# First maxima spread over more units, group 1 loaded ahead, and scratch laid out as written: a vision layer on one core

## The chip, the cores and the metric

The kernel runs on one core of one Trainium2 chip. The metric is the device time of one execution in microseconds; lower is better.

## The reference, cut to what matters

One layer of a vision transformer for 4 images of 56 x 56 = 3136 patches, width 192, 12 heads of 16, all in float32:

```python
h = patches @ W.T + b + position_embedding            # tokens
n = layernorm(h)
q, k, v = n @ Wq.T + bq, n @ Wk.T + bk, n @ Wv.T + bv
scores = q @ k.T / sqrt(16) + chebyshev_bias(alphas)  # per head, 3136 x 3136
h = h + softmax(scores) @ v
h = h + quantized_ffn(layernorm(h))                   # 192 -> 768 -> 192, exact gelu
```

## The kernel before, in words

Three phases follow each other. **token_phase** makes tokens, layer norm, q, k and v. **attention_phase** works through 4 images x 3 groups of 4 heads. **ffn_phase** first turns and normalizes the context (28 units, with `h` read back), then runs the feed-forward part.

The token phase has 28 units of 448 tokens, 7 for each image. For a unit, TensorE makes the tokens from the patches (`front`, 4 x 2 matmuls), q and k (`qk_ps`, three tiles m of 128 rows), the values (`values`, four sub-tiles), and the transposes of the next unit's normalized tokens (`turn`). VectorE adds the position embedding (`tokens`), takes the statistics, normalizes (`normal`) and subtracts (`remainder`); ScalarE and GpSimd split q and k into three bf16 parts, high, middle and low (`split_hi`, `split_mid`, L590). q and k are float32 to within those three parts: a score is a sum of two matmuls ("sets"), each over 63 or 64 rows that hold three products of 16 rows and rows of the bias. Tiles A (queries) and B (keys) of a group hold them; two heads of a pair lie in rows 0 to 63 and 64 to 127. All goes through scratch in DRAM: `qk_scratch` as [part, row, token], `h_scratch` as [token, width], `v_scratch`.

The bias is a Chebyshev expansion. At the start, before unit 0's transposes, TensorE multiplies `ba_sb` by `br_sb` seven times (L322), each product is split in three (L574, L410, L576, L583) and goes to `g_scratch`; 50 small matmuls (L327) give `neg_const`. The key's functions go from `kb_f` through `kb_b` to `kb_scratch`.

The softmax needs the largest score of each row. For group 0 of image 0 these "first maxima" are made inside the token phase: from unit 14 on, 50 tiles a unit. A tile is one matmul into one of two banks of `s_ps` (L355) and one reduce on VectorE (L471). A unit's 20 slots, written out between its own matmuls, hold 2 and 3 tiles in turn (`slot_tiles`). Each tile waits for its bank through `s_read`, and TensorE and VectorE each work in program order.

SyncE issues nearly all DMAs in order, for unit u: the tile of unit u + 2 (`load`: patches and `pe_sb`), then the stores of `h`, q and k, v of unit u. In units 8 to 13 it also loads A0 and B0 (`load_qk`, 4 DMAs of 196 KB for each product) and their bias rows (`load_bias`, 24 DMAs). At the start of the attention phase it loads A1, B1, the bias rows of groups 1 and 2 and the values V0, V1, then writes the shift rows (`shift_load`), then loads A2 and B2 in group 0. TensorE waits in `first()` for A1, B1 and both groups' bias rows, then makes the first 100 maxima of group 1, then starts group 0. During each group SyncE loads the operands of the group after next, ahead of the seven stores of `ctx`; ScalarE copies a tile of context only when the store of the one before has landed (L822).

Of the kernel before, what the change touches and what calls it, by code (L numbers as in the profile page):

```python
# [8 lines left out]
FP32 = mybir.dt.float32  # L9
# [100 lines left out]
QK_LOADS = 16 * 4 * N_PRODUCTS  # L110


def token_phase(nc, pat, wt, pe, wqk, wv, bias_r, alphas, key_rows, h_d, qk_d, v_d, g_d, kb_d, A0, B0, row_max, neg_const):

    HALF_UNITS = UNITS // 2
    assert UNITS - HALF_UNITS == 2 * TILES and HALF_UNITS % 2 == 0
    PER = CHUNKS * GROUP
    SLOTS = 20  # L120
    K1 = HIDDEN - 128
    with ExitStack() as ctx:
# [3 lines left out]
        def sem(name):  # L126
# [19 lines left out]
        br_sb = sb("br_sb", [DEG * DEG, TOKENS], FP32)  # L146
        ba_sb = sb("ba_sb", [DEG * DEG, DEG * HEADS], FP32)
        g_parts = sb("g_parts", [DEG * HEADS, 3, TOKENS], BF16)
        g_rest = sb("g_rest", [DEG * HEADS, 2, TILE], FP32)
        kb_f = sb("kb_f", [32, TOKENS], FP32)  # L150
        kb_b = sb("kb_b", [32, TOKENS], BF16)
        tile_max = sb("tile_max0", [128, 2, PAIRS, CHUNKS], FP32)
# [6 lines left out]
        wt_in = sem("t_wt_in")  # L159
        consts_in = sem("t_consts_in")  # L160
# [11 lines left out]
            sem("t_" + n) for n in ("xt_ready", "xt_copied", "qk_ready", "hi_done", "rest_done", "mid_done", "lo_done", "v_ready", "v_copied"))  # L172
        h_out = [sem(f"t_h_out{p}") for p in range(2)]
        qk_out = [sem(f"t_qk_out{p}") for p in range(2)]
        v_out = [sem(f"t_v_out{p}") for p in range(2)]
        passed = sem("passed_waits")
        a0_cleared, a0_in, row_set = sem("t_a0_cleared"), sem("t_a0_in"), sem("t_row_set")
        const_ready, const_zero, const_copied = (sem("t_" + n) for n in ("const_ready", "const_zero", "const_copied"))

# [3 lines left out]
        def no_slot(j):  # L183
            pass

        def units(eng, first, body, middle=lambda: None, unrolled=False):


            first()
            for u in (0, 1):  # L190
                body(u, u, True)
            with eng.Fori(1, HALF_UNITS // 2) as t:
                for p in (0, 1):
                    body(2 * t + p, p, True)
            middle()
            if unrolled:
                for it in range(TILES - 1):
                    for p in (0, 1):
                        body(2 * it + (HALF_UNITS + p), p, True, it)
            else:  # L200
                with eng.Fori(0, TILES - 1) as it:
                    for p in (0, 1):
                        body(2 * it + (HALF_UNITS + p), p, True, it)
            body(UNITS - 2, 0, True, TILES - 1)
            body(UNITS - 1, 1, False, TILES - 1)
# [6 lines left out]
        def half(u, p):  # L212

            return (u - p) // 2

        rows = lambda ap: ap.rearrange("(u s p) d -> u p s d", s=SUBS, p=SUB)
        pe_rows, h_rows, v_rows = rows(pe), rows(h_d), rows(v_d)

        @block.sync
        def _(sp):  # L220
            def load(u, p):
                if not isinstance(u, int) or u >= 2:
                    sp.wait_ge(tok_ready, u - 1)
                    sp.wait_ge(h_done, u - 1)
                    sp.sem_inc(passed, 1)
                sp.dma_start(pat_sb[0:PATCH_LEN, p, :], pat["x"][:, bass.ds(u * TILE, TILE)]).then_inc(tile_in[p], 16)
                sp.dma_start(pe_sb[:, p, :, :], pe_rows[bass.ds(u, 1), :, :, :].rearrange("u p s d -> p (u s) d")).then_inc(tile_in[p], 16)

            load(0, 0)
            sp.dma_start(wt_sb[:], wt).then_inc(wt_in, 16)  # L230
            sp.dma_start(ident[:], pat["ident"]).then_inc(consts_in, 16)
            sp.dma_start(wqk_sb[:, 0, :], wqk[0:128, :]).then_inc(consts_in, 16)
            sp.dma_start(wqk_sb[0:K1 + 1, 1, :], wqk[128:HIDDEN + 1, :]).then_inc(consts_in, 16)
            sp.dma_start(wv_sb[:, 0, :], wv[0:128, :]).then_inc(consts_in, 16)
            sp.dma_start(wv_sb[0:K1 + 1, 1, :], wv[128:HIDDEN + 1, :]).then_inc(consts_in, 16)
            sp.dma_start(br_sb[:], bias_r).then_inc(consts_in, 16)
            sp.dma_start(kb_f[:], key_rows).then_inc(consts_in, 16)
# [4 lines left out]
            def store(u, p):  # L242
                hold(sp, passed, h_done, u + 1)
                sp.dma_start(h_rows[bass.ds(u, 1), :, :, :].rearrange("u p s d -> p (u s) d"), h_sb[:, p, :, :]).then_inc(h_out[p], 16)
                for m in range(QK_TILES):
                    hold(sp, passed, lo_done, QK_TILES * u + (m + 1))
                    sp.dma_start(qk_d[:, m * 128:(m + 1) * 128, bass.ds(u * TILE, TILE)].rearrange("s r t -> r s t"),
                                 parts[:, p, m, :, :]).then_inc(qk_out[p], 16)
                hold(sp, passed, v_copied, u + 1)
                sp.dma_start(v_rows[bass.ds(u, 1), :, :, :].rearrange("u p s d -> p (u s) d"),  # L250
                             v_sb[:, p, :, :, :].rearrange("p s h w -> p s (h w)")).then_inc(v_out[p], 16)

            def body(u, p):
                if not isinstance(u, int) or u < UNITS - 2:
                    load(u + 2, p)
                store(u, p)

            def load_scores(n):

                load_qk(sp, A0, B0, qk_d, 0, n // len(PARTS[0]), n % len(PARTS[0]), slice(0, TOKENS), a0_in)  # L260

            def first():
                load(1, 1)
                sp.wait_ge(kb_cast, 1)
                sp.dma_start(kb_d, kb_b[:]).then_inc(consts_out, 16)
                sp.wait_ge(g_done, TILES)
                sp.dma_start(g_d.rearrange("s r t -> r s t"), g_parts[:, :, :]).then_inc(consts_out, 16)

            first()
            body(0, 0)  # L270
            body(1, 1)
            ahead = HALF_UNITS - N_PRODUCTS
            assert TILES <= ahead and ahead % 2 == 0
            with sp.Fori(1, ahead // 2) as t:
                for p in (0, 1):
                    body(2 * t + p, p)
            sp.wait_ge(consts_out, 32)
            for p in range(2):
                sp.wait_ge(qk_out[p], 16 * QK_TILES * ahead // 2)
            for n in range(N_PRODUCTS):  # L280
                load_scores(n)
                body(ahead + n, n % 2)
                if n == 0:
                    load_bias(sp, A0, B0, g_d, kb_d, 0, a0_in)
            with sp.Fori(HALF_UNITS // 2, UNITS // 2 - 1) as t:
                for p in (0, 1):
                    body(2 * t + p, p)
            body(UNITS - 2, 0)
            body(UNITS - 1, 1)
            for p in range(2):  # L290
                sp.wait_ge(h_out[p], 16 * UNITS // 2)
                sp.wait_ge(qk_out[p], 16 * QK_TILES * UNITS // 2)
                sp.wait_ge(v_out[p], 16 * UNITS // 2)

        @block.tensor
        def _(pe_):
            def front(u, p, slot=no_slot):
                pe_.wait_ge(tile_in[p], half(u, p) * 32 + 32)
# [7 lines left out]
                slot(3)  # L306

            def scores_start():
                pe_.wait_ge(a0_cleared, 2)
                pe_.wait_ge(a0_in, QK_LOADS + BIAS_LOADS)  # L310

            pe_.wait_ge(ones_set, 4)
            pe_.wait_ge(wt_in, 16)
            front(0, 0)
            pe_.wait_ge(consts_in, 16 * 7)
            pe_.wait_ge(ba_in, 16 * DEG)
            pe_.wait_ge(q_scaled, 2)

            for t in range(TILES):
                if t >= 2:  # L320
                    pe_.wait_ge(g_left, t - 1)
# [1114 lines left out]
```

## Time and profile before

| | us |
|---|---|
| median of 3 runs (6146.85 to 6152.48) | 6151.28 |
| the profiled execution | 6144.89 |
| its span on the core | 6143.1 |
| TensorE, VectorE, ScalarE busy | 5723.1, 5203.4, 4041.7 |
| first maxima on VectorE (L471, x700) | 410.5 |
| their matmuls on TensorE (L355, x700) | 272.7 |
| q and k stores, 84; A and B loads, 288 | 336 KB, 196 KB each |

Busy times are sums over the span of one profiled execution; "idle before" in a row is the time the engine stood still ahead of the instruction, with what released it. The granted clock is TensorE's, 1.00 for 2.4 GHz and 0.50 for 1.2 GHz. The ends of matmuls are modelled.

### The profile page before, as it was taken

The numbers are of one execution on the slowest core, as the hardware profiler recorded it, in microseconds if no ns is written. First come the engines' busy times: TensorE is split into PE (matmuls) and PEld (weight loads), VectorE is DVE, ScalarE is ACT, GpSimd is POOL, SyncE is SP. The second block draws the span as 40 slices with busy tenths as digits, with TensorE's granted clock in tenths as the row PEclk, the third lists the DMA queues.
The fourth block names the chain that finished last, engine by engine and source line by source line (L and its number), as shares of the span: only waits on it lengthen the run. The fifth ranks groups of instructions, "written<-read, shape, count | busy, mean of one in ns | idle before, by whom it ended". The sixth has DMA issues, their size and how long they took to land. (4 is left out here: it accounts for less than half of the span.)

```text
span 6143.1 us, 131700 instructions
## 1 busy us (share of the span) xinstructions
PE 5723.1 (93%) x44912; PEld 2051.9 (33%) x44912; DVE 5203.4 (85%) x9698; ACT 4041.7 (66%) x4877; POOL 194.9 (3%) x151
## 2 busy tenths in 40 slices
PE   7899867999999999999999999999999999999666
PEld 5322212333333333333333333333333333311344
DVE  4577757999999999999999999999999999800488
ACT  3211102777777777777777777777777777799367
POOL 2100000000000000000000000000000000000221
PEclk9655556999999999999999999999999999999878
DMA  6511134002020020030300301103002000000521
GB/s 162 130 46 51 48 64 65 6 6 43 5 33 17 5 44 6 5 43 6 42 6 6 42 6 23 27 5 43 6 5 43 6 5 6 6 6 6 169 58 40
DMA packets 183348, 205.68 MB, mean 33 GB/s; under 512 B 52641, under 2 KB 172132, under 8 KB 182692
## 3 DMA queue, kind: packets, MB, share of 16 engines
q1 hardware_dynamic: 169768, 188.13, 15.3%
q10 hardware_dynamic: 12992, 9.64, 0.6%
q8 instruction: 378, 6.19, 0.4%
q14 instruction: 210, 1.72, 0.1%
HBM read 117.87 MB, written 79.23 MB: 32 GB/s over the span
## 5 line engine op out<-in xcount | busy, mean ns | idle before, releaser
L857 DVE TENSOR_REDUCE tile_max<-s_ps 128x1 f32<-128x448 f32 x7700 | 4263.0, 616 | 183.8 <-PE s_ps L729 127.7
L831 ACT ACTIVATE P<-st_ps 128x896 f32<-128x896 f32 x4200 | 3624.4, 915 | 1180.3 <-PE st_ps L734 1175.0
L734 PE MATMUL st_ps<-A,B 64*128 64x448 bf16 x16800 | 2323.0, 350 | 23.9 <-issue 8.6
L729 PE MATMUL s_ps<-B,A 63*128 63x448 bf16 x7700 | 2104.2, 360 | 108.4 <-DMA B<-kb_scratch 82.0
L743 PE MATMUL o_ps<-P,V 128*17 128x448 f32 x16800 | 1987.4, 545 | 0.7 <-ACT P L831 0.7
L729 PEld LDWEIGHTS s_ps<-B,A 63*128 63x128 bf16 x7700 | 547.0, 93 | 2184.1 <-DVE tile_max L857 1862.0
L734 PEld LDWEIGHTS st_ps<-A,B 64*128 64x128 bf16 x16800 | 939.8, 95 | 633.8 <-ACT P L831 252.5
L471 DVE TENSOR_REDUCE tile_max<-s_ps 128x1 f32<-128x448 f32 x700 | 410.5, 620 | 163.2 <-PE s_ps L355 146.7
L743 PEld LDWEIGHTS o_ps<-P,V 128*17 128x17 f32 x16800 | 279.1, 95 | 464.5 <-issue 433.8
L1083 DVE RECIPROCAL rec<-c_ps 112x48 f32<-112x48 f32 x28 | 12.5, 448 | 410.3 <-PE c_ps L1026 409.8
L355 PE MATMUL s_ps<-B,A 63*128 63x448 bf16 x700 | 272.7, 550 | 64.8 <-DVE tile_max L471 64.7
L541 ACT CAST parts<-qk_ps 128x448 bf16<-128x448 f32 x84 | 44.6, 530 | 338.7 <-PE qk_ps L369 338.7
L1171 POOL TENSOR_TENSOR h<-h,att 112x768 f32 (+1 forms) x28 | 50.5, 1804 | 4952.3 <-DVE att L1087 4912.6
L355 PEld LDWEIGHTS s_ps<-B,A 63*128 63x128 bf16 x700 | 53.3, 101 | 353.9 <-DVE tile_max L471 299.5
L1209 PE MATMUL f_ps<-xqt,w1t 96*128 96x448 bf16 x336 | 95.3, 415 | 74.9 <-ACT act_sb L1307 70.9
L1307 ACT ACTIVATE act_sb<-f_ps,b,s 128x448 f32<-128x448 f32 x168 | 108.2, 726 | 43.4 <-DVE hc L1280 42.8
L367 PE MATMUL qk_ps<-xt,wqk_sb 128*128 128x448 f32 x168 | 124.9, 838 | 9.1 <-DVE rest L462 9.1
L369 PE MATMUL qk_ps<-xt,wqk_sb 65*128 65x448 f32 x168 | 122.2, 822 | 0.0
L1026 PE MATMUL c_ps<-ident_f,cx 128*112 128x128 f32 x336 | 58.2, 342 | 64.3 <-DMA cx<-ctx_scratch 61.3
L590 POOL TENSOR_TENSOR parts<-rest,parts 128x448 bf16<-128x448 f32 x84 | 86.2, 1033 | 738.5 <-ACT parts L537 738.5
L301 PE MATMUL tok_xt_ps<-wt_sb,pat_sb 65*112 65x192 f32 x224 | 78.4, 480 | 29.3 <-DMA pe_sb<-in_pe 22.7
L565 ACT COPY v_sb<-v_ps 112x768 f32<-112x768 f32 x28 | 22.4, 799 | 112.3 <-PE v_ps L346 112.3
(123 smaller groups left out, 1673.9 us busy)
## 6 DMA issues: line engine op xcount, KB each, us to landing
qk_scratch<-parts SPq DMA_DIRECT2D x84, 336.0 KB, 2.5
A<-qk_scratch SPq DMA_DIRECT2D x144, 196.0 KB, 14.9
B<-qk_scratch SPq DMA_DIRECT2D x144, 196.0 KB, 17.1
ctx_scratch<-ctx_sb SPq DMA_DIRECT2D x84, 224.0 KB, 1.9
cx<-ctx_scratch SPq DMA_DIRECT2D x28, 672.0 KB, 5.3
v_scratch<-v_sb SPq DMA_DIRECT2D x28, 357.0 KB, 4.1
V<-v_scratch SPq DMA_DIRECT2D x12, 816.0 KB, 30.5
pe_sb<-in_pe SPq DMA_DIRECT2D x28, 336.0 KB, 4.6
```

Source lines behind the costliest of these rows:

```text
L355: nc.tensor.matmul(s_ps[:, i % 2, 0:TILE], A0[at, r, 0, k * CHUNK:(k + 1) * CHUNK], B0[at, r, 0, it * TILE:(it + 1) * TILE], start=True, s ...
L367: nc.tensor.matmul(qk_ps[:, bank, 0:TILE], wqk_sb[:, 0, m * 128:(m + 1) * 128], xt[:, p, 0, :], start=True, stop=False)
L369: nc.tensor.matmul(qk_ps[:, bank, 0:TILE], wqk_sb[0:K1 + 1, 1, m * 128:(m + 1) * 128], xt[0:K1 + 1, p, 1, :], start=False, stop=True).then ...
L471: nc.vector.reduce_max(tile_max[:, e, r, k:k + 1], s_ps[:, i % 2, 0:TILE], axis=AX.X).then_inc(s_read, 1)
L590: nc.gpsimd.tensor_tensor(parts[:, p, m, LO, :], rest[:, i, :], parts[:, p, m, MID, :], ALU.subtract).then_inc(lo_done, 1)
L729: nc.tensor.matmul(s_ps[:, (first_bank[g] + t) % SB, 0:TILE], A[g][at, r, 0, k * CHUNK:(k + 1) * CHUNK], B[g][at, r, 0, m * TILE:(m + 1) * ...
L734: return nc.tensor.matmul(st_ps[:, r, e, 0:TILE], B[g][at, r, s, k * CHUNK:(k + 1) * CHUNK], A[g][at, r, s, it * TILE:(it + 1) * TILE], st ...
L743: mm = nc.tensor.matmul(o_ps[32 * h:32 * h + VW, 0:TILE], V[g][:, k, h, :], P[:, (g + step) % PB, h // 2, h % 2, :], start=(k == 0), stop= ...
L831: nc.scalar.activation(P[:, (g + step) % PB, r, :, :], st_ps[:, r, :, 0:TILE], ACT.Exp).then_inc(p_done, 1)
L857: nc.vector.reduce_max(tile_max[:, e, r, k, m:m + 1], s_ps[:, (first_bank[g] + t) % SB, 0:TILE], axis=AX.X).then_inc(s_read, 1)
L1209: mm = nc.tensor.matmul(f_ps[:, m % FB, 0:TILE], w1t[:, c, m * 128:(m + 1) * 128], xqt[:, c, :], start=(c == 0), stop=(c == 1))
L1307: nc.scalar.activation(act_sb[:, m, :], f_ps[:, m % FB, 0:TILE], ACT.Gelu, bias=b1[:, m:m + 1], scale=s1[:, m:m + 1]).then_inc(S["gelu_don ...
```

## The change

- Token phase: first maxima are made from unit 9 on (`FROM = TILES + 2`), in pairs, so a slot has 2 tiles or none, in the order of the attention phase's tiles; all 700 results are kept and reduced at the end in four instructions instead of one running maximum for each tile of queries. All loops over units are written out.
- The bias work moves into units 0 to 6 (one product in each) and 7 (the 50 constant matmuls), in `s_ps` instead of `qk_ps` and `v_ps`. `br_sb`, `kb_f`, `g_parts` and `kb_b` lie in A1 and B1, which are free until then. The weights are loaded before them.
- A0, B0's first set and bias rows are loaded behind the stores of unit 7; the second set and the bias rows of A1, B1 behind unit 9; the sets of A1, B1 behind units 11 and 13, with V0. Attention then loads only the bias rows of group 2 and V1 at its start, and waits for group 2's at the place where it is first used.
- Scratch: `h_scratch` is [unit, row, sub-tile, width] and `qk_scratch` is [unit, row, m, part, token], so that a store writes one run for each partition. `load_qk` reads it in runs of 448 tokens, with 8 DMAs of 98 KB for each product. `pe` is passed in the layout of its tile and no longer repeated four times.

```diff
-def load_qk(eng, A, B, qk_d, g, s, n, tokens, loaded):
+def load_qk(eng, A, B, qk_d, g, s, n, units, loaded):
     pa, pb = PARTS[s][n]
     for t, part, base in ((A, pa, 0), (B, pb, HIDDEN)):
-        lo = base + g * GROUP * HEAD_DIM
-        rows = qk_d[part, lo:lo + GROUP * HEAD_DIM, tokens].rearrange("(r e d) t -> e d r t", r=PAIRS, e=2)
-        for e in range(2):
-            at = e * HALF_ROWS + n * HEAD_DIM
-            eng.dma_start(t[at:at + HEAD_DIM, :, s, 0:TOKENS], rows[e]).then_inc(loaded, 16)
+        m, lo = divmod(base + g * GROUP * HEAD_DIM, 128)
+        for r in range(PAIRS):
+            for e in range(2):
+                row, at = lo + (2 * r + e) * HEAD_DIM, e * HALF_ROWS + n * HEAD_DIM
+                eng.dma_start(t[at:at + HEAD_DIM, r, s, 0:TOKENS].rearrange("d (u t) -> d u t", t=TILE),
+                              qk_d[units, row:row + HEAD_DIM, m, part, :].rearrange("u d t -> d u t")).then_inc(loaded, 16)
...
-        def slot_tiles(p, slot):
-            share = PER // 2
-            return range(p * share + share * slot // SLOTS, p * share + share * (slot + 1) // SLOTS)
+        def slot_tiles(u, slot):
+            if u < FROM:
+                return range(0)
+            q, of = (u - FROM) * SLOTS + slot, (UNITS - FROM) * SLOTS
+            return range(2 * (MAXES // 2 * q // of), 2 * (MAXES // 2 * (q + 1) // of))
...
+            for u in range(UNITS):
+                if u + 2 < UNITS:
+                    load(u + 2)
+                store(u)
+                if u == TILES - 1:
+                    sp.wait_ge(kb_cast, 1)
+                    sp.dma_start(kb_d, kb_b).then_inc(consts_out, 16)
+                    sp.wait_ge(g_done, TILES)
+                    sp.dma_start(g_d.rearrange("s r t -> r s t"), g_parts).then_inc(consts_out, 16)
+                if u == TILES:
+                    batch_stored(qk_out, QK_TILES)
+                    for n in range(len(PARTS[0])):
+                        load_qk(sp, A[0], B[0], qk_d, 0, 0, n, slice(0, TILES), scores_in)
+                    sp.wait_ge(consts_out, 32)
+                    sp.wait_ge(const_ready, 1)
+                    load_bias(sp, A[0], B[0], g_d, kb_d, 0, bias0_in)
+                if u == TILES + 2:
+                    for n in range(len(PARTS[0])):
+                        load_qk(sp, A[0], B[0], qk_d, 0, 1, n, slice(0, TILES), rest_in)
+                    load_bias(sp, A[1], B[1], g_d, kb_d, 1, rest_in)
+                if u == TILES + 4:
+                    for n in range(len(PARTS[0])):
+                        load_qk(sp, A[1], B[1], qk_d, 1, 0, n, slice(0, TILES), rest_in)
+                if u == TILES + 6:
+                    for n in range(len(PARTS[0])):
+                        load_qk(sp, A[1], B[1], qk_d, 1, 1, n, slice(0, TILES), rest_in)
+                    batch_stored(v_out, 1)
+                    load_values(sp, V0, v_d, 0, 0, rest_in)
...
+                if u == FROM:
+                    pe_.wait_ge(const_copied, 2 * GROUPS)
+                    pe_.wait_ge(cleared, 4)
+                    pe_.wait_ge(scores_in, QK_LOADS // SETS)
+                    pe_.wait_ge(bias0_in, BIAS_LOADS)
...
+            dve.wait_ge(s_read, MAXES + 2)
+            of_head = tile_max[:].rearrange("p (k r m e) -> p e r k m", r=PAIRS, m=TILES, e=2)
+            for e in range(2):
+                for r in range(PAIRS):
+                    nc.vector.reduce_max(row_max[:, e, r, :], of_head[:, e, r, :, :], axis=AX.X).then_inc(max_done, 1)
...
-            load(0, 1)
-            load_bias(sp, A[1], B[1], g_d, kb_d, 1, bias_in[1])
-            load_values(0, 0)
-            load_bias(sp, A[2], B[2], g_d, kb_d, 2, bias_in[2])
-            load_values(0, 1)
+            load_bias(sp, A[2], B[2], g_d, kb_d, 2, bias_in)
+            load_values(sp, V[1], v_d, 1, 0, v_in[1])
...
-                pe.wait_ge(qk_in[1], QK_LOADS)
-                pe.wait_ge(bias_in[1], BIAS_LOADS)
-                pe.wait_ge(bias_in[2], BIAS_LOADS)
...
-    h_d = nc.dram_tensor("h_scratch", [ALL, HIDDEN], FP32).ap()
-    qk_d = nc.dram_tensor("qk_scratch", [3, QK, ALL], BF16).ap()
+    h_d = nc.dram_tensor("h_scratch", [UNITS, SUB, SUBS, HIDDEN], FP32).ap()
+    qk_d = nc.dram_tensor("qk_scratch", [UNITS, 128, QK_TILES, 3, TILE], BF16).ap()
```

## Rows read from the trace of the kernel before

**Rows 1.** Windows: window, length, busy of PE, PEld, DVE, ACT, POOL; clock; DMA share; GB/s

```profile
500.00:600.00 100.00, 90.17 (x206) 29.07 (x206) 74.85 (x148) 10.92 (x21) 6.19 (x6) 0.50 0.15 44
```

**Rows 2.** The page: granted clock in 40 slices of 153.6 us, tenths

```profile
PEclk9655556999999999999999999999999999999878
```

**Rows 3.** Waits, 0 to 1200 us: total us, times, longest us

```profile
PE tok_xt_ps L301 <- DMA pe_sb<-in_pe: 22.7, 4, 16.5
```

**Rows 4.** Timeline at the seam: start us, us, engine, line, what, [idle before <- releaser]

```profile
874.73 0.26 DVE L507 TENSOR_TENSOR row_max<-row_max,tile_max 128x100 f32<-128x100 f32 x1
...
879.95 0.29 DVE L875 COPY shift_rows<-s_ps 100x256 bf16<-100x256 bf16 x1 [0.60 <-PE s_ps L751]
...
961.94 0.90 PE L729 MATMUL s_ps<-B,A 63*128 63x448 bf16 x3 [82.03 <-DMA B<-kb_scratch]
...
963.26 52.60 PE L729 MATMUL s_ps<-B,A 63*128 63x448 bf16 x99 [0.42 <-DVE tile_max L857]
```

**Rows 5.** Timeline of TensorE inside a unit with maxima

```profile
500.23 0.56 PE L355 MATMUL s_ps<-B,A 63*128 63x448 bf16 x2
500.72 0.98 PE L346 MATMUL v_ps<-wv_sb,xt 65*112 65x192 f32 x2
501.63 0.95 PE L355 MATMUL s_ps<-B,A 63*128 63x448 bf16 x2
502.90 0.55 PE L355 MATMUL s_ps<-B,A 63*128 63x448 bf16 x1 [0.32 <-DVE tile_max L471]
503.38 0.98 PE L344 MATMUL v_ps<-wv_sb,xt 128*112 128x192 f32 x2
...
515.58 1.86 PE L367 MATMUL qk_ps<-xt,wqk_sb 128*128 128x448 f32 x2
```

**Rows 6.** Timeline of SyncE: stores of units 7, 8 and of units 14, 15

```profile
135.54 0.34 SPq L250 DMA_DIRECT2D v_scratch<-v_sb  x1
...
145.85 0.45 SPq L250 DMA_DIRECT2D v_scratch<-v_sb  x1
...
251.04 10.51 SPq L247 DMA_DIRECT2D qk_scratch<-parts  x3
...
297.22 10.51 SPq L247 DMA_DIRECT2D qk_scratch<-parts  x3
```

**Rows 7.** Timeline of TensorE at the start

```profile
5.55 2.87 PE L301 MATMUL tok_xt_ps<-wt_sb,pat_sb 65*112 65x192 f32 x8 [5.55 <-DMA wt_sb<-in_wt]
16.88 3.23 PE L322 MATMUL qk_ps<-br_sb,ba_sb 36*72 36x448 f32 x4 [8.46 <-DMA ba_sb<-in_alphas]
...
32.97 10.73 PE L327 MATMUL v_ps<-ba_sb,br_sb 6*128 6x12 f32 x50 [1.60 <-DVE g_rest L410]
...
48.89 2.87 PE L301 MATMUL tok_xt_ps<-wt_sb,pat_sb 65*112 65x192 f32 x8 [1.14 <-ACT xt L548]
```

**Rows 8.** Timeline of SyncE from the seam on: issues and their time

```profile
879.53 0.89 SPq L106 DMA_DIRECT2D A<-qk_scratch  x2
...
981.51 28.71 SPq L682 DMA_DIRECT2D V<-v_scratch  x1
1075.15 0.40 SPq L704 DMA_DIRECT2D ctx_scratch<-ctx_sb  x1
```

**Rows 9.** Windows: a stretch in which only A and B are loaded

```profile
984.00:988.00 4.00, 4.00 (x8) 0.78 (x8) 4.00 (x8) 0.00 (x0) 0.00 (x0) 0.50 1.02 124
```

**Rows 10.** Timeline of VectorE in the same unit as rows 5

```profile
500.82 1.16 DVE L471 TENSOR_REDUCE tile_max<-s_ps 128x1 f32<-128x448 f32 x2 [0.77 <-PE s_ps L355]
```

**Rows 11.** Groups of VectorE by line, 400 to 800 us: busy us, mean ns

```profile
L471 DVE TENSOR_REDUCE tile_max<-s_ps 128x1 f32<-128x448 f32 x435 | 255.2, 620 | 98.4 <-PE s_ps L355 88.4
```

**Rows 12.** Windows at the start of the feed-forward phase

```profile
5800.00:5850.00 50.00, 23.55 (x152) 19.98 (x153) 37.11 (x130) 2.57 (x13) 22.35 (x13) 0.84 0.95 263
```

**Rows 13.** Windows in units 9 and 10, before any maxima

```profile
150.00:160.00 10.00, 10.00 (x17) 5.20 (x16) 5.86 (x18) 2.63 (x6) 1.26 (x2) 0.50 0.89 161
...
190.00:200.00 10.00, 9.05 (x44) 6.57 (x43) 4.91 (x16) 5.11 (x11) 3.08 (x4) 1.00 0.77 200
```

More of the change, by code:

```diff
@@ L181, in token_phase @@
         block = ctx.enter_context(nc.Block())
[L183 to L205, printed above, removed]
@@ L219, in _, with of_tile, stored, load @@
+        def of_tile(t):
+            j, e = divmod(t, 2)
+            j, m = divmod(j, TILES)
+            return (*divmod(j, PAIRS), m, e)
+        def stored(sems, u, each):
+            c, p = int(u >= TILES), u % 2
+            first = TILES * c
+            return sems[c][p], 16 * each * len([w for w in range(first, u + 1) if w % 2 == p])
+        pe_rows, h_rows = pe, h_d
+        v_rows = v_d.rearrange("(u s p) d -> u p s d", s=SUBS, p=SUB)
         @block.sync
         def _(sp):
-            def load(u, p):
-                if not isinstance(u, int) or u >= 2:
+            def load(u):
+                p = u % 2
+                if u >= 2:
@@ L253, in body @@
[L253 to L293, printed above, removed]
+            sp.dma_start(kb_f, key_rows).then_inc(bias_in, 16)
+            for u in range(UNITS):
[26 more added lines that the diff above has]
+                    load_values(sp, V0, v_d, 0, 0, rest_in)
@@ L295, in _, with front @@
+            for u in (UNITS - 2, UNITS - 1):
+                sp.wait_ge(h_out[u % 2], 16 * UNITS // 2)
+                sp.wait_ge(*stored(qk_out, u, QK_TILES))
+                sp.wait_ge(*stored(v_out, u, 1))
+            sp.wait_ge(rest_in, QK_LOADS // SETS * (2 * SETS - 1) + BIAS_LOADS + 32)
         @block.tensor
         def _(pe_):
-            def front(u, p, slot=no_slot):
-                pe_.wait_ge(tile_in[p], half(u, p) * 32 + 32)
+            def front(u, slot=lambda j: None):
+                p = u % 2
+                pe_.wait_ge(tile_in[p], u // 2 * 32 + 32)
@@ L381, in body @@
                     slot(15)
-                values(u, p, 2, slot)
+                values(u, 2, slot)
                 slot(17)
-                values(u, p, 3, slot).then_inc(v_ready, 1)
+                values(u, 3, slot).then_inc(v_ready, 1)
                 slot(19)
-            units(pe_, lambda: turn(0, 0), body, scores_start, unrolled=True)
+            pe_.wait_ge(ones_set, 4)
+            pe_.wait_ge(wt_in, 16)
+            front(0)
+            pe_.wait_ge(ident_in, 16)
+            turn(0)
+            pe_.wait_ge(w_in, 16 * 4)
+            pe_.wait_ge(q_scaled, 2)
+            for u in range(UNITS):
+                body(u)
         @block.vector
@@ L509, in scores_start @@
-            def scores_start():
-                dve.sem_inc(max_done, 1)
-                nc.vector.memset(row_max[:], LOWEST).then_inc(row_set, 1)
-                for t in (A0, B0):
-                    nc.vector.memset(t[:, :, :, TOKENS:PADDED], 0.0).then_inc(a0_cleared, 1)
-                dve.wait_ge(row_set, 1)
-            def first():
-                inverse(0, 0)
-                normal(0, 0, range(SUBS))
-            tokens(0, 0)
-            statistics(0, 0, range(SUBS))
-            moments(0, 0)
@@ L523, in _ @@
-            bias_parts()
-            units(dve, first, body, scores_start)
+            tokens(0)
+            statistics(0, range(SUBS))
+            moments(0)
+            dve.wait_ge(w_in, 16 * 4)
+            scale = 1.0 / math.sqrt(HEAD_DIM)
+            nc.vector.tensor_scalar(wqk_sb[:, 0, 0:HIDDEN], wqk_sb[:, 0, 0:HIDDEN], scale, None, ALU.mult).then_inc(q_scaled, 1)
+            nc.vector.tensor_scalar(wqk_sb[0:K1 + 1, 1, 0:HIDDEN], wqk_sb[0:K1 + 1, 1, 0:HIDDEN], scale, None, ALU.mult).then_inc(q_scaled, 1)
@@ L526, in _ @@
+            inverse(0)
+            normal(0, range(SUBS))
+            for u in range(UNITS):
+                body(u)
+            dve.wait_ge(s_read, MAXES + 2)
[3 more added lines that the diff above has]
+                    nc.vector.reduce_max(row_max[:, e, r, :], of_head[:, e, r, :, :], axis=AX.X).then_inc(max_done, 1)
+            dve.wait_ge(max_done, 2 * PAIRS)
         @block.scalar
@@ L633, in attention_phase @@
         ident_cast = sem("a_ident_cast")
-        bias_in = [sem(f"a_bias_in{g}") for g in range(GROUPS)]
+        bias_in = sem("a_bias_in2")
         cleared = sem("a_cleared")
```

394 lines of the change are left out of this document (196 added, 198 removed).

## The prediction, made before the changed kernel was built or timed

> **What bounds the kernel now.** I read the windows of 100 us first. They show three stages: the token stage up to 875 us, the attention stage, and the feed-forward stage. The change touches the first, the seam behind it, and some transfers. In its second half the token stage holds TensorE 90% busy and VectorE 75% at a granted clock of 0.50, which is the 1.2 GHz level [rows 1]; by the page's slices the clock is low from some 230 us to 900 [rows 2]. The list of waits names TensorE's wait for the load of `pe_sb`, 16.5 us at worst [rows 3]. The timeline at the seam shows the largest single hole: the last work on first maxima is at 874.73, the first score rows of attention (`shift_rows`) are ready at 879.95 + 0.29, and TensorE starts at 961.94 after an idle 82.03, released by the loads of A1, B1 and of the bias rows. A hundred matmuls (x99 and the ones before) then run for 54 us before group 0 begins [rows 4].
>
> The timeline of TensorE inside a unit is the most telling view [rows 5]. A unit has 20 slots, with 2, 3, 2, 3... tiles. A slot of two costs 500.72 - 500.23 = 0.49 us: its tiles lie on different row halves and run side by side. A slot of three costs 503.38 - 501.63 = 1.75 us, since there are only two banks and the third matmul waits until VectorE has read one. A unit takes 297.22 - 251.04 = 46.2 us [rows 6], so its own work is 46.2 - 10 x 0.49 - 10 x 1.75 = 23.8 us. So the third tile of every other slot costs 10 x 1.26 = 12.6 us of each unit.
>
> **The change part by part.**
>
> *Start.* Unit 0 begins at 48.9 now, behind the bias functions (16.88) and the 50 constant matmuls (32.97 to 43.7) [rows 7]. After the change unit 0 needs its tile, the identity and the weights only. TensorE has had its first front by 8.4 [rows 7]; `h`, statistics, inverse and normalization take some 5 us on VectorE, the transposes and the copies 3: I put unit 0 at 16, 33 us earlier. The bias work is not removed. Two matmuls of some 1.6 us together at the low clock (3.23 for four [rows 7]), half that at the high one, go into each of units 0 to 6: 7 x 0.9 = +6. The constants go into unit 7: 10.7 us at the pace of the row, about half at the high clock, plus the copies, the wait for `consts_out` and four memsets on VectorE, behind which the normalization for unit 8 is queued: +8.5. Unit 7 ended at 135.5 [rows 6], so now at 135.5 - 33 + 6 + 8.5 = 117.
>
> *First loads.* From here on 24 DMAs of q and k (100 KB each, 2.4 MB) and 24 of bias rows (1.56 MB) for set 0 must land before unit 9 starts; only unit 8 (145.85 - 135.54 = 10.3 us [rows 6]) covers them. SyncE issues two in 0.89 us [rows 8], some 19 us for all. While such loads ran alone, the DMA engines were full at 124 GB/s [rows 9]: 4.0 MB take 32 us. The new pieces are 896 bytes where there were 6272, and no row shows such a load; bounds are the issue time, 19 us, and twice the row's time, 64. I take 32, since the 16 destination rows of each DMA stay the same. Unit 9 then starts at 117 + 1 + 32 + 1 = 151 (138 to 183); TensorE stands still for some 23 us. Everything behind this on SyncE (the tile of unit 10, the stores of unit 8) waits too and lands just behind it. What this replaces is the stall of 16.5 us that the same loads cause now [rows 3].
>
> The Trainium skill (SBUF — State Buffer, "Door 1: The DMA port swizzle") says that a DMA's rate depends on how many of the 16 ports its partitions reach. The row's 124 GB/s with full engines agrees; by that rule short pieces run at the same rate, which is the value that I took from the row.
>
> *Units 9 to 27.* All 700 maxima remain, 350 pairs over 19 x 20 = 380 slots, never three: 18.4 pairs a unit. TensorE at the low clock needs 23.8 + 18.4 x 0.49 = 32.8 us. A reduce occupies VectorE 255.2 / 435 = 0.587 us [rows 11], so 36.8 of them 21.6; its other work is 0.7485 x 46.2 - 50 x 0.587 = 5.3 us a unit [rows 1, 11]. That is 26.9, not the bound, but near. Its latency is. A pair's first reduce starts 0.59 behind the matmul (500.23, 500.82 [rows 5, 10]), each next one some 0.53 later (1.16 for two [rows 10]), and frees its bank 0.07 after its 0.61 us. So the second bank is free 1.80 us after a pair began, where a short slot (0.91 us of unit work behind 0.49) would want it at 1.40. The second matmul comes 0.4 late, as in 501.63 [rows 5], the next pair finds both free, and two periods come to 3.16 rather than 2.8. That is 0.2 in each of some 13 short slots; the six slots behind the q and k matmuls (1.86 [rows 5]) cover theirs. A unit so has 35.3 at the low clock with no help, and 32.8 with no such stall. I take 34.5. The stage ends at 151 + 19 x 34.5 - 4 (the last unit has no front or transposes) = 802.5, against 875: -72.
>
> *Other loads.* Group 0's second set with the bias of group 1 (unit 9), and two more sets and V0 (units 11, 13), are 4.0, 2.4 and 3.2 MB: 32, 19 and 26 us at the row's rate, inside units of 34. SyncE issues nothing else meanwhile, so `load` for the unit after next comes late by as much, with a unit to spare. Cost nothing; if the cover is gone, what they exceed 34 us by.
>
> *End of the stage.* Four reduces of 128x175 in place of one small maximum, and their wait: +2.
>
> *Seam.* A1, B1 and their bias rows are there. TensorE can start when the score rows are turned, 880.3 - 874.8 = 5.5 us behind the end, as now; the wait from there to 961.94 goes: -81.6. The next that could be late is `shift_load(0, 0)`, queued on SyncE behind bias rows of group 2 (1.56 MB) and V1 (0.8 MB): some 20 to 25 us, under the 54 us of the first maxima [rows 4].
>
> *Attention.* 48 DMAs for 24 per group, 22 us of issue for 11, then V with 28.71 [rows 8]. The first store of `ctx` comes about 59 us into a group (1075.15 against 963.26 + 52.60 [rows 4, 8]); hidden, 0.
>
> *Feed-forward.* The windows at its start show full DMA engines, 0.95 at 263 GB/s [rows 12]. A third of those bytes is `h`, now in pieces of 3072 bytes for 768. Between nothing and a tenth of that stage's 110 us; -5.
>
> Sum: -72 + 2 - 81.6 - 5 = -157. The profiled execution took 6144.9; that gives 5988. The median of the runs is 6.4 above it: **5995 us**.
>
> **Rivals.**
>
> *The clock rises in the units.* TensorE now stays at 0.50 for all units with maxima, at 90% busy [rows 1, 2]. But its own work without maxima, unbroken, ran at 0.50 in 150 to 160 and was at 1.00 in 190 to 200, at 9.05 of 10 us busy [rows 13]. With the third tiles gone, some 14 us of each unit (slots 4 to 9) have no gap. If that raises the clock, VectorE becomes the bound and a unit is at 26.9 plus waits, some 30.5: 19 x 4 = 76 us less, 5919. Against it: the pairs hold half the array each, and at the high clock TensorE would be idle nearly half of the time and fall back. The Trainium skill (TensorE: Matmul & The Clock Gate, "What's actually happening") puts it as "the default state is throttled, and activity releases the throttle"; the rows at 150 and 190 us agree, no row shows it for this mix.
>
> *The units gain only what is spread.* If VectorE's other work (tokens, normalization; 5.3 us in all) lies between a pair and its reduces so that banks are held most of the time, each slot pays 0.2 to 0.3 more: unit 38, +66, 6062. The present trace hides this behind the triples.
>
> *Short pieces load at half the rate.* Then the first load costs +32, and the three later ones overrun their unit by 30, 4 and 18: +84, 6079.
>
> *Slower than before.* The doubled issues in attention delay the `ctx` store. ScalarE needs the store of tile 0 before it copies tile 1, 118 us into a group. Loads and V take some 45 us now; from 118 on each of ten groups waits, and at 140 us the sum is 10 x 22 = 220 above 5995, 6215. Nothing in the rows points at a rate that far down.
>
> *It does not do what it says.* Group 1 could be in place and the seam still last because of another wait; the shifts' chain of 5.5 us is all that I see, so this has little chance and is within the 2% left over.
>
> **How the numbers follow.** Forecast 40%, clock rises 27%, little gain in units 19%, half rate 8%, slower 3%, others 3%. Around the forecast a unit of 33 to 36 gives 5966 to 6024. The range reaches from the clock's case with the first load at its issue time (5919 - 13) to the little gain (6062), with a few us for the rounding of the start and of the feed-forward term: 5900 to 6070. Within 0.2%, about what a measurement of this kernel can tell from no change, lies hardly anything: 1%. Faster 96%, slower 3%.
>
> **What would show it.** The windows of the token stage: end at 790 to 815, granted clock 0.50 behind 151 us. SyncE's stores of v 34 to 35 us apart from unit 10 on; 30 to 31 and a clock above 0.55 speak for the first rival. TensorE idle some 23 us ahead of unit 9. The seam's wait gone, first matmul of attention some 6 us behind the last maximum, `shift_load` landed before group 0. Groups of attention as long as now. The prediction falls if the units take under 32 or over 37 us, or if unit 9 starts after 185.

## The result and the profile after

The changed kernel takes **6009.5 us** (median of 4 runs, 6003.0 to 6022.3), the kernel before 6151.6 in the same comparison: a ratio of 0.977, 95% interval 0.9755 to 0.9791. The prediction, 5995 with a range of 5900 to 6070, holds. The profiled execution took 6003.04, with a span of 6001.3, 141.8 under that of before; the sum had forecast 157. It is the fastest of the four, and they differ by 19 us, so a difference of a few us between two single runs below shows nothing by itself.

The windows show the stage that changed (columns as in [rows 1], which the row from 500 us answers):

```profile
110.00:120.00 10.00, 10.00 (x22) 6.11 (x21) 4.32 (x18) 3.19 (x7) 3.01 (x3) 0.50 0.25 93
140.00:150.00 10.00, 0.00 (x0) 0.00 (x0) 0.00 (x0) 0.00 (x0) 0.00 (x0) 0.50 1.07 115
...
500.00:600.00 100.00, 99.77 (x235) 36.33 (x234) 75.98 (x152) 13.76 (x27) 8.24 (x8) 0.50 0.20 63
600.00:700.00 100.00, 100.00 (x234) 36.70 (x234) 77.39 (x158) 14.43 (x29) 9.27 (x9) 0.50 0.21 66
```

TensorE now has next to no gap in the units with maxima (99.77 where [rows 1] have 90.17), and its granted clock is still 0.50 (but for some 10 us near 460, at 1.00, after which it fell back). In 140 to 150 nothing computes: the first loads. The list of waits and the timeline of TensorE say how long, and what happens before it, in unit 7 (they answer [rows 3] and [rows 7]):

```profile
PE tok_xt_ps L292 <- DMA pe_sb<-in_pe: 34.1, 2, 31.1
```

```profile
99.49 8.16 PE L309 MATMUL s_ps<-ba_sb,A 6*128 6x12 f32 x50
...
164.21 1.59 PE L292 MATMUL tok_xt_ps<-wt_sb,pat_sb 65*112 65x192 f32 x4 [31.14 <-DMA pe_sb<-in_pe]
```

Inside a unit a slot never holds three tiles, and the pairs alternate as the prediction worked out, side by side (0.56) and with the second 0.4 late (0.95), where [rows 5] have a pair and a triple:

```profile
513.99 0.95 PE L339 MATMUL s_ps<-B,A 63*128 63x448 bf16 x2
514.87 0.98 PE L329 MATMUL v_ps<-wv_sb,xt 65*112 65x192 f32 x2
515.78 0.56 PE L339 MATMUL s_ps<-B,A 63*128 63x448 bf16 x2
516.27 0.98 PE L292 MATMUL tok_xt_ps<-wt_sb,pat_sb 65*112 65x192 f32 x2
```

At the seam the wait of 82.03 in [rows 4] is gone: the longest that is left is 5.86. The four reductions of the stage's end and the start of attention, in the timelines of VectorE and TensorE:

```profile
831.40 1.06 DVE L517 TENSOR_REDUCE row_max<-tile_max 128x25 f32<-128x175 f32 x4
```

```profile
836.43 0.45 PE L741 MATMUL s_ps<-ident_b,shift 128*100 128x128 bf16 x2 [5.86 <-ACT ident_b L802]
837.27 0.92 PE L719 MATMUL s_ps<-B,A 63*128 63x448 bf16 x3 [0.39 <-DVE shift_rows L864]
838.61 52.61 PE L719 MATMUL s_ps<-B,A 63*128 63x448 bf16 x99 [0.42 <-DVE tile_max L846]
```

By stretches, before and after: last maximum at 874.99 and 831.40 (-43.6, forecast -72); from there to the first matmul of attention 87.0 and 5.9 us (-81.1, forecast -79.6 with the reductions); attention from its first to its last matmul 4774.3 and 4763.9 (-10.4, forecast 0); the feed-forward behind it 406.9 and 400.2 (-6.7, forecast -5).

Of the token stage's 43.6 us, some 16 come before unit 14: its first matmul is at 231.40 before, and at 215.15 in the run of experiment 2 below, which from there on deals out its tiles as before. The other 27 are the difference between that run's stage end and the changed kernel's.

### The profile page after: what moved, and what is told of

It is laid out like the page before. It is cut to its first block and busy times, and to the rows that moved or that the text cites. A ratio compares the mean times of both kernels' runs of the same rounds, so it can differ in the third digit from the quotient of the medians.

```text
span 6001.3 us, 130719 instructions
## 1 busy us (share of the span) xinstructions
PE 5741.0 (96%) x44912; PEld 2060.3 (34%) x44912; DVE 5197.2 (87%) x9694; ACT 4037.2 (67%) x4877; POOL 194.9 (3%) x151
## 5 line engine op out<-in xcount | busy, mean ns | idle before, releaser
L719 PE MATMUL s_ps<-B,A 63*128 63x448 bf16 x7700 | 2103.0, 360 | 24.1 <-DVE tile_max L846 16.9
L339 PE MATMUL s_ps<-B,A 63*128 63x448 bf16 x700 | 250.0, 548 | 4.2 <-DVE tile_max L471 4.2
L1296 ACT ACTIVATE act_sb<-f_ps,b,s 128x448 f32<-128x448 f32 x168 | 107.9, 726 | 43.6 <-DVE hc L1269 43.3
L292 PE MATMUL tok_xt_ps<-wt_sb,pat_sb 65*112 65x192 f32 x224 | 86.5, 511 | 42.1 <-DMA pe_sb<-in_pe 34.1
```

The source lines that it names most:

```text
L339: nc.tensor.matmul(s_ps[:, t % 2, 0:TILE], A[0][at, r, 0, k * CHUNK:(k + 1) * CHUNK], B[0][at, r, 0, m * TILE:(m + 1) * TILE], start=True, ...
L719: nc.tensor.matmul(s_ps[:, (first_bank[g] + t) % SB, 0:TILE], A[g][at, r, 0, k * CHUNK:(k + 1) * CHUNK], B[g][at, r, 0, m * TILE:(m + 1) * ...
L1296: nc.scalar.activation(act_sb[:, m, :], f_ps[:, m % FB, 0:TILE], ACT.Gelu, bias=b1[:, m:m + 1], scale=s1[:, m:m + 1]).then_inc(S["gelu_don ...
```

## The experiments

Spans are compared with the changed kernel's 6001.3 us, and the end of the token stage (start of the four reductions of `row_max`) with its 831.4. Up to unit 7 the code of all these kernels is nearly the same, and yet unit 7 ends between 118.1 and 128.0 in their profiles: a stage end is uncertain by some us for that alone.

**1 to 3. Which part of the change does what: later start, pairs, both.**

```diff
-    FROM = TILES + 2
+    FROM = 2 * TILES       # from14_pairs; from18_pairs has 18, and later loads at 19, 21, 23
-                if u == TILES + 2:    (and + 4, + 6: the later loads)
+                if u == 2 * TILES + 1:    (and + 3, + 5)
```

> The changed kernel with the first maxima from unit 14 on as before the change, 25 pairs in a unit of 20 slots (15 slots with one pair, 5 with two), and the later loads moved behind units 15, 17 and 19, so that units 9 to 13 are plain. Theory A (what paid is that no slot holds three tiles): a second pair in a slot costs about 1.3 us, so a unit with maxima takes 23.8 + 20 x 0.49 + 5 x 1.27 + 2 = 42 us, five plain units take 10.4 each, and the token stage ends near 164 + 52 + 14 x 42 - 4 = 800 us, no later than the changed kernel's 831. Rival B (what paid is the spreading over 19 units): a unit takes 46 us as before and the stage ends near 856.

> The same with tiles dealt out singly, so that slots hold two and three in turn, as before the change. Theory A: a unit takes 46 us again (five of the 25 pairs' worth saved is given back), stage end near 164 + 52 + 14 x 46.2 - 4 = 859. Rival B: the same as with pairs, since only the number of units counts.

```diff
-            return range(2 * (MAXES // 2 * q // of), 2 * (MAXES // 2 * (q + 1) // of))
+            return range(MAXES * q // of, MAXES * (q + 1) // of)
```

> The changed kernel with the first maxima from unit 18 on, 35 pairs in each of 10 units, later loads behind units 19, 21 and 23. Theory A with its second half (a unit with maxima runs its own work at the low clock, 23.8 us where a plain one takes 10.4): a unit takes 23.8 + 20 x 0.49 + 15 x 1.27 + 1 = 53.7, nine plain ones 10.4, stage end near 164 + 94 + 537 - 4 = 791. Rival B (spreading pays): units of 35 x 1.8 + 24 = 87 us or so, stage end above 1000. If the clock were high in plain units only by chance, plain units would take 24 each and the stage would end near 910.

Measured:

| first maxima | tiles dealt | unit, us | stage end | span |
|---|---|---|---|---|
| unit 9 (changed kernel) | pairs | 35 | 831.4 | 6001.3 |
| unit 14 | pairs | 44.2 | 830.5 | 6002.7 |
| unit 14 | twos and threes | 46.2 | 858.6 | 6028.5 |
| unit 18 | pairs | 60.2 | 858.4 | 6032.1 |

Dealing in pairs is worth 2.0 us a unit, 28 us in all, as theory A had it. Spreading them from unit 14 to unit 9 is worth nothing: the five further units then run their own work at the low clock (23.8 us for some 10), which eats what the second pairs cost. But theory A also had the later start as a gain, with ends at 800 and 791, and that didn't come: they are 830.5 and 858.4, with units of 44.2 and 60.2 where 42 and 53.7 were expected. I had put a second pair in a slot at 1.27. The timeline of TensorE with first maxima from 18 has 577.18 - 574.90 = 2.28 us for a slot of two pairs, where one pair takes 0.49, so the second costs 1.79:

```profile
574.90 0.56 PE L339 MATMUL s_ps<-B,A 63*128 63x448 bf16 x2
576.17 1.08 PE L339 MATMUL s_ps<-B,A 63*128 63x448 bf16 x2 [0.71 <-DVE tile_max L471]
577.18 1.86 PE L360 MATMUL qk_ps<-xt,wqk_sb 128*128 128x448 f32 x2
```

**4 and 5. What keeps the clock low.**

```diff
-  reduce_max(tile_max[:, t:t + 1], s_ps[:, t % 2, 0:TILE], ...)
+  reduce_max(tile_max[:, t:t + 1], s_ps[:, t % 2, 0:64], ...)      # short_reduces, full_rows
+                        at = slice(0, 128)                          # full_rows alone
```

> The changed kernel with each reduce of a first maximum over 64 of its 448 columns (this leaves out most of the maximum; softmax uses it as a shift only). VectorE then frees a bank within 0.3 us and TensorE never waits. Theory C (the low clock follows from TensorE's waits for banks): with no waits the clock rises and a unit takes 12 to 20 us. Rival D (the clock stays low for this mix of work even unbroken): 0.50 throughout, a unit takes 32.8 us, which is TensorE's own work at the low clock, and the stage ends near 164 + 19 x 32.8 - 4 = 783.

> The changed kernel with reductions over 64 of the 448 columns, and with matmuls of the maxima that use all 128 rows of the array and not 63 of one half. It leaves part of the computation out: the maxima are those of 64 keys and of sums of two heads. With 64-column reductions and half-row matmuls the granted clock stayed at 0.50 and a unit took 32.1 us. If half-filled matmuls are what keeps the clock low, it rises to 1.00 here and a unit takes some 20 us (stage end near 550). If the clock doesn't follow the rows used, it stays at 0.50, the two matmuls of a pair no longer run beside each other, 0.86 us where a pair took 0.49, and a unit takes 23.8 + 18.4 x 0.86 = 39.6 us (stage end near 915).

The windows of the run with short reductions, and then those of the run with full rows beside them:

```profile
400.00:500.00 100.00, 100.00 (x250) 36.58 (x250) 41.34 (x172) 15.67 (x31) 9.65 (x9) 0.50 0.21 67
```

```profile
400.00:500.00 100.00, 98.71 (x475) 60.72 (x474) 76.81 (x326) 29.41 (x60) 18.05 (x18) 1.00 0.38 124
```

With short reductions TensorE waits for nothing, a unit takes 32.1 us (the 32.8 of the prediction's floor), and the clock stays at 0.50 for 300 us at 100.00 busy. The one edit between this run and the second is that the maxima's matmuls use 128 rows instead of 63. There the clock is 1.00 from 304 us on (before that it moved between the levels, and TensorE waited 59.6 us in all for `pe_sb`), a unit takes 16.8 us, the stage ends at 521.2 and the span is 5695.3. So in this mix it is neither the gaps nor VectorE that hold TensorE at 1.2 GHz, but the half-row matmuls of the maxima. With that edit two things change together: the rows that a matmul uses, and that the two of a pair no longer run side by side. No run has half-row matmuls one behind the other, so which of the two counts is open. The Trainium skill (TensorE: Matmul & The Clock Gate, "What's actually happening") has the clock depend on how busy TensorE has been; in the first of these rows it was busy throughout and stayed low, so here the measurement goes beyond that rule. The start of attention, where the edit does nothing, bears on this in the run with full rows:

```profile
528.00:580.00 52.00, 51.54 (x99) 9.82 (x99) 51.30 (x97) 0.65 (x2) 0.00 (x0) 0.50 0.82 106
587.00:640.00 53.00, 53.00 (x474) 18.75 (x471) 51.51 (x93) 39.84 (x47) 0.00 (x0) 1.00 0.23 31
```

Behind the idle 6 us of the seam, the first hundred maxima of attention, of 63 rows each, run at 0.50. They start one every 0.53 us, at the pace of their reductions, and not side by side; so the low clock does not need two side by side, but here nothing else runs and the pace is VectorE's, so this is not the unit's case. The clock goes to 1.00 when group 0 begins, in which matmuls of 63 and 64 rows alternate with others of 128 rows (P, V). So half rows don't hold the clock down in every mix.

**6 to 8. The seam and the two layouts, each undone alone.**

```diff
# seam_undone: out of the token stage, and back at the start of attention
-                    load_bias(sp, A[1], B[1], g_d, kb_d, 1, rest_in)
-                        load_qk(sp, A[1], B[1], qk_d, 1, 0, n, slice(0, TILES), rest_in)
-                        load_qk(sp, A[1], B[1], qk_d, 1, 1, n, slice(0, TILES), rest_in)
-                    load_values(sp, V0, v_d, 0, 0, rest_in)
# h_old_layout
-    h_d = nc.dram_tensor("h_scratch", [UNITS, SUB, SUBS, HIDDEN], FP32).ap()
+    h_d = nc.dram_tensor("h_scratch", [ALL, HIDDEN], FP32).ap()
# qk_long_runs, with the load_qk of before
-    qk_d = nc.dram_tensor("qk_scratch", [UNITS, 128, QK_TILES, 3, TILE], BF16).ap()
+    qk_d = nc.dram_tensor("qk_scratch", [3, QK, ALL], BF16).ap()
```

> The changed kernel with the loads of A1, B1, of the bias rows of group 1 and of V0 back at the start of attention, as in the kernel before; the units stay as changed. My theory: the seam's 82 us were this load alone, so the stretch from the last maximum to the first matmul of attention goes from 5.9 us back to 80 to 87, and the whole time to about 6003 + 80 = 6083. The rival: part of those us belonged to other things that the change removed (the last store of qk_scratch, long runs, the wait for group 2), then the stretch is under 75 or over 92 us. If the loads had cost the units something, the stage would also end before 831 us by 2 us or more; I expect 831 within 1 us.

> The changed kernel with h_scratch in its old layout, rows of 768 bytes for each DMA piece where there are 3072 now. My theory: the 6.7 us that the feed-forward stage lost (106.1 us from the end of the attention to the output of the feed-forward's first part, from 112.8) came from this layout alone, so it returns: the feed-forward stage 406 to 407 us from 400.1. The rival: the gain is from the order of loads at the stage's start, and the stage stays at 400. Token stage unchanged within 1 us (end at 831).

> The changed kernel with qk_scratch in its old layout: q and k are loaded in 4 DMAs of runs of 6272 bytes for each set and product where there are 8 of runs of 896 bytes. The rule taken in the prediction was that the length of a run doesn't change a load's rate. If that holds for the first loads too, the wait of TensorE for pe_sb ahead of unit 9 stays at 31 us within 3. If short runs load faster, as the narrow loads at the start of attention showed (137 to 139 GB/s for 122 to 132 of before), it is 3 to 5 us longer, and the token stage ends at 834 to 836. If the doubled issues on SyncE (19 us) are what delays unit 10's tile, it is 5 to 10 us shorter.

The seam undone gives a span of 6078.2, 77 us more, and 83.4 us from the last maximum to the first matmul of attention (80 to 87 expected). The waits of TensorE in that run begin with what [rows 4] had as 82.03:

```profile
PE s_ps L712 <- DMA B<-kb_scratch: 78.0, 1, 78.0
```

The stage ends at 827.7 there, 3.7 us before the changed kernel's, but 2.2 of these are there when unit 9 starts (162.0 and 164.2), where the edit has done nothing yet. What the loads under the units cost shows in one place: the changed kernel's second wait for `pe_sb`, 34.1 - 31.1 = 3.0 us ahead of unit 11, is missing here. I had put it at nothing. The 10 us at the high clock gave the changed kernel 1.6 back.

The old layout of `h_scratch` gives a feed-forward of 398.3 us, not 407. My theory falls: over the changed kernel and the eleven others that keep its new layout the same stretch is between 397.6 and 407.9, so the -6.7 is within the scatter, and no gain of the layout is shown. Its token stage ends at 834.2, 2.8 later, where I had expected 831 within 1.

The old layout of `qk_scratch` ends the token stage at 840.9 (expected 834 to 836; the third case, shorter, did not come; of the 9.5 us, 2.9 are there at unit 9's start, and its second wait for `pe_sb` is 39.6 - 31.6 = 8.0 where it was 3.0), and its attention takes 4774.1 us, as before the change. The changed kernel and all eleven others with short runs have 4757 to 4764. The difference is in single groups: from the first store of `ctx` of a group to that of the next 399.4, 397.4, 406.1 and 398.8 us, in the changed kernel 397.6, 397.5, 404.5 and 397.6. So the -10 in attention, which I first took for scatter, goes with the layout of `qk_scratch`, by one profile of each kernel. Through which engine it comes is not settled. Most of it is idle time of TensorE in attention: 50.9 us before, 49.3 with the long runs, 42.8 after; the waits of `st_ps` that nothing in the profile explains (issue) are 8.6, 6.7 and 3.1 of these.

**9 to 12. Two edits that beat the changed kernel.** ScalarE copies one head's 63 rows of 128 columns of tile A (queries; the buffer is called `keys` all the same) into a buffer whose other rows are zero, and TensorE uses all 128 rows:

```diff
+        keys = sb("keys", [128, KEYS, 2, CHUNK], BF16)
...
+   nc.scalar.copy(keys[at, j % KEYS, e, :], A[0][at, r, 0, k * CHUNK:(k + 1) * CHUNK]).then_inc(keys_set, 1)
...
-   nc.tensor.matmul(s_ps[:, t % 2, 0:TILE], A[0][at, r, 0, k * CHUNK:(k + 1) * CHUNK],
-                    B[0][at, r, 0, m * TILE:(m + 1) * TILE], start=True, stop=True).then_inc(s_full, 1)
+   nc.tensor.matmul(s_ps[:, t % 2, 0:TILE], keys[:, t // (2 * TILES) % KEYS, e, :],
+                    B[0][:, r, 0, m * TILE:(m + 1) * TILE], start=True, stop=True).then_inc(s_full, 1)
```

The other spreads the 48 first loads over four units:

```diff
+                if u in (TILES, TILES + 1):
+                    load_bias(sp, A[0], B[0], g_d, kb_d, 0, bias0_in, (u - TILES,))
+                for n in {TILES + 2: (0,), TILES + 3: (1, 2)}.get(u, ()):
+                    load_qk(sp, A[0], B[0], qk_d, 0, 0, n, slice(0, TILES), scores_in)
-    FROM = TILES + 2
+    FROM = 12
```

> The changed kernel with whole reductions, in which each matmul of the maxima uses all 128 rows of the array and still gives the score of one head: ScalarE copies the 63 rows of a head for 128 keys into a small zero-filled buffer, some five copies a unit, and TensorE takes its stationary operand from there. In the run with full rows and 64-column reductions TensorE stood at 1.00 and a unit took 16.8 us. Theory A, the rows used decide the clock: it rises here too, VectorE bounds the unit at 36.8 x 0.587 + 5.3 = 26.9 us plus waits, some 29 to 30, and the token stage ends at 164 + 19 x 29.5 - 4 = 720; whole time 6003 - 111 = 5892. Theory B, full rows need TensorE nearly without gaps, and with VectorE as the bound it would be busy some 60% of the time: the clock falls back to 0.50, where full-row pairs are serial, a unit takes 23.8 + 18.4 x 0.86 = 39.6 us, the stage ends at 912 and the whole time is 6084. Between them, a clock that changes within units, mean 0.6 to 0.9, unit 31 to 37.

> The changed kernel with first maxima from unit 12 on, in the half-row form, and with the loads for them spread: bias rows of the two halves behind units 7 and 8, q and k behind 9 and 10; the later loads behind 13, 15 and 17. My theory: TensorE's 31 us for the tile of unit 10 come from the 48 loads in one block behind unit 8, so most of them go; the 16 units take 37.5 us each (23.8 + 21.9 x 0.49 = 34.5 at least, plus a second pair in one slot of ten and the bank waits), units 8 to 11 some 11 each, and the stage ends at 123 + 4 x 11 + 5 + 16 x 37.5 - 4 = 768 to 800. The rival: the loads wait in line ahead of each tile wherever they stand, so each block gives 10 us of wait of its own, and the stage ends at 810 or later, no gain over 831 beyond 20 us. Whole time some 5950 to 5980.

> The kernel with full-row matmuls of the maxima and the zero-filled buffer of keys, unaltered, for its interval beside the kernel before: 5865 us within 10, ratio 0.953. In the units VectorE was 94 to 97% busy and a unit took 27 to 28 us.

> Both edits together: full-row matmuls from the zero-filled buffer, and first maxima from unit 12 on with spread loads. With full rows the stage is bound by VectorE, whose work is fixed: 700 x 0.587 = 411 us for the reductions, and 16 x 5.3 = 85 us for the rest of the units. From unit 12's start at 178 (the run with spread loads) the stage ends at 178 + 411 + 85 + 5 = 679, 20 us before the 699 of the kernel with full rows from unit 9; whole time 5865 - 20 = 5845. The rival: two or three pairs in each slot hold TensorE's own work up at VectorE's pace, so that the units' own matmuls aren't hidden any more, and the stage ends at 699 or later.

| kernel | unit, us | stage end | time, us | ratio to before |
|---|---|---|---|---|
| changed | 35 | 831.4 | 6009.5 (4 runs) | 0.977 |
| full rows | 27.2 | 693.5 | 5864.2 (4 runs) | 0.953 (0.9513 to 0.9545) |
| spread loads | 39.8 | 814.8 | 5979.0 (one) | |
| both | 31 | 681.4 | 5853.2 (4 runs) | 0.951 (0.9495 to 0.9527) |

The rows of the table are zeroed_keys_again, spread_loads and zeroed_spread. A single earlier run of the full-row kernel took 5864.9; in its profile the stage ended at 698.4, so this number differs by 5 us between two profiles of one kernel.

Windows of the full-row kernel, and its VectorE in a unit:

```profile
500.00:600.00 100.00, 81.62 (x302) 37.94 (x300) 97.17 (x206) 24.55 (x58) 10.32 (x10) 0.95 0.25 80
500.40:524.30 23.90, 18.61 (x70) 8.13 (x68) 23.61 (x52) 6.12 (x14) 2.12 (x3) 1.00 0.24 78
524.30:527.70 3.40, 3.30 (x13) 2.42 (x13) 2.23 (x5) 0.00 (x0) 0.98 (x1) 0.50 0.25 101
```

```profile
445.47 8.81 DVE L479 TENSOR_REDUCE tile_max<-s_ps 128x1 f32<-128x448 f32 x16 [0.34 <-PE s_ps L347]
```

Theory A holds, and with less waiting than I had put (720 and 5892 were expected): VectorE is the bound at 97% busy, TensorE 82% busy at 0.95, and sixteen reductions follow each other without a gap. The 0.95 is a mean: the clock does change inside the units, as the case between the theories had it, but it is at 0.50 only for 3 to 7 us of a unit of 27, at 1.00 for the rest. A pair on full rows is no longer side by side, and it still wins 145 us on the whole time, since it brings the clock. The spread loads cut the wait for `pe_sb` from 34.1 us to 16.2 in four parts:

```profile
PE tok_xt_ps L293 <- DMA pe_sb<-in_pe: 16.2, 4, 7.4
```

but a unit took 39.8 where I expected 37.5, 37 us in 16 units, so the stage ended at 814.8: in the range of the rival (810 or later, under 20 us gained), though not for its reason, 10 us of wait for each block. On top of full rows the spread gives 11 us more (every run of it lay below every run of the other), not 20; the stage end, 681.4, is close to the 679 expected.

## Why the prediction was right, and its misses

**Start and units 0 to 6.** Unit 0 began at 15.43 (16) and unit 6 ended at 98.05. Right.

**Unit 7.** It ended at 123.1, not 117. The constants took 8.16 us where some 5.4 were put: they began at 1.00, some 3 us later the clock was at 0.50, and it stayed there to the end of the unit (the window from 110; it was 0.87 to 1.00 in 70 to 98). The term counted the constants and the unit's own work at the high clock: mis-sized by 6 us. In all thirteen profiles with the constants in unit 7 the clock falls 1.5 to 3 us after their start, for 10 to 20 us, and the unit takes 20.3 to 25.1 us where 18.9 were put, so the 6 are the upper end of a scatter. No run has unit 7 without them, so that they are the cause is likely and not shown.

**First loads.** Unit 9 began at 164.2: 31.1 us of idle TensorE where 23 were put. The tile of unit 10 landed 39.4 us after the issue of the first load, where 32 and 1 were put. The rate was not 124 GB/s throughout:

```profile
136.00:140.00 4.00, 0.00 (x0) 0.00 (x0) 0.00 (x0) 0.00 (x0) 0.00 (x0) 0.56 1.15 158
144.00:148.00 4.00, 0.00 (x0) 0.00 (x0) 0.00 (x0) 0.00 (x0) 0.00 (x0) 0.50 0.96 91
```

q and k alone move at 158, faster than the row had it; the bias rows behind them at 91, with the engines full as well. Pieces of 6272 bytes, which here only the bias rows have, run until 162.3, by then between the stores of unit 8 (2.2 MB with the tile of unit 10). So the working's "lands just behind it", 1 us for what waits behind the loads, is the weak step, together with one rate for all loads. That the bias rows' destinations of four or five partitions are the reason was not tried. The price of short pieces was no error: with long runs the wait is 31.6, unit 9 starts at 167.1, 2.9 later, and the windows in which q and k move alone have 149 GB/s. That the length of a piece costs nothing is what the working took from the port rule of the Trainium skill (SBUF — State Buffer, "Door 1: The DMA port swizzle"). The figure there for 16 partitions is 104 GB/s. The rates of q and k here, 124 to 158, are above it, so the rows bear out the direction at most: few partitions, less than the 263 of [rows 12]. Half rate, the third rival, is excluded.

**Units 9 to 27.** 667 us where 651.5 were put, 15.7 more. The fifteen units from 11 on take 35.0 each (236.3 to 761.4), close to the 35.3 that the working had for all bank waits at the low clock; 34.5 was my deduction from it, without a row for it, and makes 7.6 of the 15.7. The wait of 3.0 for the tile of unit 12 makes most of 3.3 in unit 10. The last two units take 70.0 for 65.0: that the last one saves 4 us did not come. The floor of 32.8 is met by the run with short reductions (32.1).

**The seam.** Right as a mechanism and in size: 77 us come back when it is undone. The loads moved under the units were said to cost nothing; they cost the wait of 3.0.

**Attention and feed-forward.** "Hidden, 0" missed 10 us that go with the layout of `qk_scratch`. The -5 for `h` rested on bytes and not on a wait; the experiment shows no such gain, so its agreement with -6.7 is chance.

The misses add: stage end +29, seam -1.5, attention -10.4, feed-forward -1.7, together +15, which takes 5988 to 6003. So the total is nearer than its largest part: the token stage was 29 us off, and half of that was made good by stretches that gained more than their terms, one of them without a cause that could be shown.

**The first rival**, a rising clock, did not come in the changed kernel. Of the two arguments against it, "the pairs hold half the array each" was the one that counted: with it removed the clock went to 1.00. "At the high clock TensorE would be idle nearly half of the time and fall back" was wrong in size: the full-row kernel has 0.86 to 0.95 in the windows from 300 to 600, with TensorE 80 to 83% busy, and falls back for 3 to 7 us of a unit. One reading was too short as well: before, the clock is at 0.50 to 1018 and not to 900, through the seam and the first hundred maxima of attention.

## What to carry to other kernels

When TensorE is busy all the time and its granted clock still reads 0.50, look at the rows that its matmuls use before you take away gaps: here filling the array with zeros cost array time and nearly doubled the clock for everything on the engine. Once an engine's work has been spread evenly, ask for each unit added to the spread what it pays there; here five more units paid in clock what they saved in waits. And undo each part alone: the feed-forward's term agreed with its measured value without having its cause, and a term put at nothing held 10 us.

## What the runs showed of the hardware that I had not expected

Two kernels that differ in 63 or 128 rows of one kind of matmul have granted clocks of 0.50 and 1.00 for hundreds of microseconds, with TensorE 100 and 99% busy. In thirteen profiles the granted clock fell to 0.50 within 3 us of the start of fifty matmuls of 6 rows and 12 columns, TensorE busy all through them, and stayed there for 10 to 20 us. A second pair of matmuls in a slot costs 1.8 us at the low clock, where the first costs 0.49, because two banks are all that a pair and its reductions have. And pieces of 896 bytes load no slower than pieces of 6272: 158 GB/s and 149 at full share in the same place of two kernels.
